# Causal attention: value products for two steps in a row, three probability buffers, tokens normalised in place

### What is the reference?

```python
def _L1_attn_ref(x, Wq, Wk, Wv, Wo):
    q = (x @ Wq.T).reshape(b, s, H, HD).transpose(0, 2, 1, 3)
    k = (x @ Wk.T).reshape(b, s, H, HD).transpose(0, 2, 1, 3)
    v = (x @ Wv.T).reshape(b, s, H, HD).transpose(0, 2, 1, 3)
    scores = jnp.einsum('bhqd,bhkd->bhqk', q, k) / jnp.sqrt(jnp.float32(HD))
    rel = (jnp.arange(s)[None, :] - jnp.arange(s)[:, None]).astype(jnp.float32)
    scores = scores - (alibi_slopes(H)[:, None, None] * rel)[None]
    scores = jnp.where(causal_mask[None, None], scores, -jnp.inf)
    attn = jax.nn.softmax(scores, axis=-1)
    out = jnp.einsum('bhqk,bhkd->bhqd', attn, v)
    return out.transpose(0, 2, 1, 3).reshape(b, s, d) @ Wo.T

x = x + _layernorm(_L1_attn_ref(_layernorm(x, axis=-1), Wq, Wk, Wv, Wo), axis=-1)
```

### Which lines change?

The probabilities get a third buffer, in the place of `x_in`. `mix` runs for two steps in a row, after the scores of every even step from step 2 on. In units after quads 1 and 2 of a batch the last two products of the earlier unit run behind the first scores of the next one, and the copy, the transposes and the division of that half move back by one step. The next tokens are loaded straight into `xn`, which shares its memory with `part_lo`, and are normalised there in place; their load waits for the last writer of `part_lo` instead of for the last normalisation.

```diff
--- before.py
+++ after.py
@@ -1429,8 +1429,9 @@
 
         ident, banks = k.ident, k.banks
 
-        x_in, x_out = k.x[:, 0:BT, :], k.x[:, BT:2 * BT, :]
-        prob = k.x[:, 2 * BT:, :].rearrange("p t e -> p (t e)").rearrange("p (a h n) -> p a h n", a=2, n=G)
+        PROBS = 3
+        x_out = k.x[:, 0:BT, :]
+        prob = k.x[:, BT:, :].rearrange("p t e -> p (t e)").rearrange("p (a h n) -> p a h n", a=PROBS, n=G)
         ROWS = P // SLOTS
         HEADS = SLOTS * QPAIRS
 
@@ -1510,6 +1511,10 @@
         def is_first(b):
             return isinstance(b, int) and b == 0
 
+        def ends_late(quad):
+
+            return quad in (1, 2)
+
         def schedule(eng, project_qk, project_v, attend, finish, settle):
 
 
@@ -1567,7 +1572,7 @@
 
                 def project_qk(b):
                     if is_first(b):
-                        sp.dma_start(grouped(x_in), tokens_of(b)).then_inc(s_x_in, 16)
+                        sp.dma_start(grouped(xn), tokens_of(b)).then_inc(s_x_in, 16)
                         sp.dma_start(rows_raw, consts["alibi"].rearrange("a s r q p n -> (a s r q p) n"))\
                           .then_inc(s_rows_raw, 16)
                         sp.dma_start(late_raw, consts["late_key"]).then_inc(s_late, 16)
@@ -1592,8 +1597,8 @@
 
                 def attend(unit, ahead, turned, norm, settled):
                     if norm is not None:
-                        wait_before(sp, s_xn, BT * norm)
-                        sp.dma_start(grouped(x_in), tokens_of(norm)).then_inc(s_x_in, 16)
+                        wait_before(sp, s_qk_lo, 8 * norm)
+                        sp.dma_start(grouped(xn), tokens_of(norm)).then_inc(s_x_in, 16)
                     if unit is not None and unit[1] == 2:
                         sp.dma_start(grouped(x_out), tokens_of(unit[0])).then_inc(s_x_out, 16)
                     if turned is not None:
@@ -1733,7 +1738,8 @@
                                              skip_group_check=True)
                         last.then_inc(s_m, 1)
 
-                    def mix(n):
+                    def mix(n, quad=unit and unit[1]):
+                        u = 4 * unit[0] + quad
                         qg, kt = S_STEPS[n]
                         at = first_query(n)
                         if kt >= GT * qg:
@@ -1749,12 +1755,12 @@
                                 pe.wait_ge(s_ctx, 2 * u)
                         for h in range(HEADS):
                             last = pe.matmul(banks[32 * h:32 * h + D + 1, PV_BANK + qg, at:G],
-                                             value[:, kt, quad * HEADS + h, :], prob[:, n % 2, h, 0:G - at],
+                                             value[:, kt, quad * HEADS + h, :], prob[:, n % PROBS, h, 0:G - at],
                                              start=kt == 0, stop=kt == GT * (qg + 1) - 1)
                         last.then_inc(s_pv, 1)
 
                     for n in range(STEPS):
-                        if n == 2 and unit is not None and quad:
+                        if unit is not None and quad and n == 2 + ends_late(quad - 1):
                             turn(b, quad - 1, 1)
                         if n == 5 and turned is not None:
 
@@ -1771,9 +1777,14 @@
                                 scores(n, h)
                             if ahead is not None:
                                 maxima(n, h)
-                        if unit is not None and n:
+                        if unit is not None and n == 0 and ends_late(quad - 1):
+                            mix(STEPS - 2, quad - 1)
+                            mix(STEPS - 1, quad - 1)
+                        if unit is not None and n and n % 2 == 0:
+                            mix(n - 2)
                             mix(n - 1)
-                    if unit is not None:
+                    if unit is not None and not ends_late(quad):
+                        mix(STEPS - 2)
                         mix(STEPS - 1)
 
                 def finish(b, more):
@@ -1875,11 +1886,11 @@
                         for h in range(HEADS):
                             i = HEADS * n + h
                             act.wait_ge(s_s, SCORES * u + i + 1)
-                            if h == 0 and not (isinstance(u, int) and u == 0 and n < 2):
-                                act.wait_ge(s_pv, STEPS * u + max(n - 1, 0))
-                            act.activation(prob[:, n % 2, h, 0:G - at], banks[:, S_BANK + i % BANKS, 0:G - at], ACT.Exp)\
+                            if h == 0 and not (isinstance(u, int) and u == 0 and n < PROBS):
+                                act.wait_ge(s_pv, STEPS * u + n + 1 - PROBS)
+                            act.activation(prob[:, n % PROBS, h, 0:G - at], banks[:, S_BANK + i % BANKS, 0:G - at], ACT.Exp)\
                                .then_inc(s_exp, 1)
-                        if n == 0 and quad:
+                        if quad and n == 0 + ends_late(quad - 1):
                             mixed_out(b, quad - 1, 1)
                         if n == 5:
                             mixed_out(b, quad, 0)
@@ -1912,7 +1923,7 @@
                 def token_stats(b, t):
                     if t == 0:
                         wait_before(dve, s_x_in, 16 * b + 16)
-                    dve.bn_stats(stats[:, t, :], x_in[:, t, :]).then_inc(s_stat, 1)
+                    dve.bn_stats(stats[:, t, :], xn[:, t, :]).then_inc(s_stat, 1)
 
                 def token_moments(b):
                     for t in range(BT):
@@ -1923,9 +1934,8 @@
                     dve.wait_ge(s_dev, b + 1)
                     dve.reciprocal(rstd[:], std[:]).then_inc(s_inv, 1)
                     dve.wait_ge(s_inv, b + 1)
-                    dve.wait_ge(s_xt, 4 * b)
                     for t in range(BT):
-                        dve.tensor_scalar(xn[:, t, :], x_in[:, t, :], moments[:, t, 0:1], rstd[:, t:t + 1],
+                        dve.tensor_scalar(xn[:, t, :], xn[:, t, :], moments[:, t, 0:1], rstd[:, t:t + 1],
                                           ALU.subtract, ALU.mult).then_inc(s_xn, 1)
 
                 def project_qk(b):
@@ -2000,7 +2010,7 @@
                                .then_inc(s_top_rows, 1)
                         if unit is not None:
                             b, quad = unit
-                            if n == 2 and quad:
+                            if quad and n == 2 + ends_late(quad - 1):
                                 normalise(b, quad - 1, 1)
                             if n == 7:
                                 normalise(b, quad, 0)
@@ -2093,7 +2103,7 @@
                         for h in range(HEADS):
 
                             wait_before(pool, s_exp, SCORES * u + HEADS * n + h + 1)
-                            tri = prob[:, n % 2, h, 0:P]
+                            tri = prob[:, n % PROBS, h, 0:P]
                             pool.affine_select(out=tri, in_=tri, pattern=[[1, P]], compare_op=ALU.is_ge,
                                                fill=0.0, base=0, channel_multiplier=-1).then_inc(s_causal, 1)
```

### What does the profiler show before the change?

How to read it: one execution, slowest core, us unless ns; L and a number is a source line. 1 busy time by engine, 2 the same in 40 slices (tenths; PEclk the granted TensorE clock), 3 DMA queues, 4 the chain that set the end, 5 groups by cost and what they waited for, 6 DMA issues and landing times. The chain is left out here.

```text
span 1772.3 us, 28367 instructions
## 1 busy us (share of the span) xinstructions
PE 1474.0 (83%) x8601; PEld 1072.0 (60%) x8601; DVE 1150.7 (65%) x2445; ACT 797.5 (45%) x1509; POOL 566.8 (32%) x765
## 2 busy tenths in 40 slices
PE   2887887757897999935989998999899998558997
PEld 2464545435686888924656665666666664346776
DVE  4678878673344666453977766776777671256886
ACT  2333333213454333221156655665566667445552
POOL 1341516044212555460112222222222223214664
PEclk9888878767898999967799999999999999858999
DMA  4000000009760000049424523452353210040001
GB/s 142 0 1 1 1 0 0 1 1 182 145 149 1 1 24 24 36 94 178 81 76 83 99 38 122 62 100 38 120 81 57 45 43 2 24 145 1 25 24 48
DMA packets 87544, 101.57 MB, mean 57 GB/s; under 512 B 51840, under 2 KB 66608, under 8 KB 85872
## 3 DMA queue, kind: packets, MB, share of 16 engines
q1 hardware_dynamic: 68314, 90.55, 22.1%
q10 hardware_dynamic: 17910, 8.67, 2.5%
q0 software_dynamic: 1184, 0.70, 0.6%
HBM read 68.82 MB, written 29.36 MB: 55 GB/s over the span
## 5 line engine op out<-in xcount | busy, mean ns | idle before, releaser
L1880 ACT ACTIVATE x<-banks 128x512 f32<-128x512 f32 (+3 forms) x768 | 337.7, 495 | 236.7 <-PE banks L1715 232.2
L1993 DVE TENSOR_REDUCE d_top<-banks 128x1 f32<-128x512 f32 (+3 forms) x512 | 270.5, 583 | 90.5 <-PE banks L1732 61.4
L2097 POOL TENSOR_SCALAR_AFFINE_SELECT x<-x 128x128 f32<-128x128 f32 x512 | 147.7, 292 | 559.2 <-ACT x L1880 547.9
L1715 PE MATMUL banks<-d_queries,d_keys 128*128 128x512 f32 (+3 forms) x768 | 294.3, 392 | 23.6 <-ACT x L1880 13.5
L1728 PE MATMUL banks<-d_keys,d_queries 128*128 128x512 f32 (+3 forms) x768 | 282.9, 377 | 22.1 <-DMA d_queries<-d_scratch 12.1
L1715 PEld LDWEIGHTS banks<-d_queries,d_keys 128*128 128x128 f32 x768 | 143.8, 190 | 136.4 <-ACT x L1880 101.9
L1728 PEld LDWEIGHTS banks<-d_keys,d_queries 128*128 128x128 f32 x768 | 151.9, 198 | 53.2 <-DVE d_top L1993 26.6
L1751 PE MATMUL banks<-x,d_value 128*17 128x512 f32 (+3 forms) x1536 | 161.2, 491 | 1.1 <-POOL x L2097 0.9
L1993 DVE TENSOR_REDUCE d_top_late<-banks 128x1 f32<-128x512 f32 (+3 forms) x256 | 112.4, 486 | 39.6 <-PE banks L1732 37.8
L1732 PE MATMUL banks<-d_late,d_ident_r 128*128 128x128 f32 x512 | 123.0, 241 | 0.0
L2439 POOL TENSOR_TENSOR f_square<-f_relu 128x512 f32<-128x512 f32 x64 | 85.4, 1359 | 84.5 <-ACT f_relu L2316 84.3
(11 more groups left out here) (358 smaller groups left out, 3496.3 us busy)
## 6 DMA issues: line engine op xcount, KB each, us to landing
d_keys<-d_scratch SPq DMA_DIRECT2D x93, 128.0 KB
d_queries<-d_scratch SPq DMA_DIRECT2D x93, 128.0 KB
x<-residual SPq DMA_DIRECT2D x8, 1024.0 KB, 7.6
d_scratch<-d_part_hi SPq DMA_DIRECT2D x32, 256.0 KB, 2.2
d_scratch<-d_part_lo SPq DMA_DIRECT2D x32, 256.0 KB, 3.1
c_raw_b<-in_L_ffn_fc_B_dram SPq DMA_DIRECT2D x20, 256.0 KB, 5.6
c_raw_a<-in_L_ffn_fc_A_dram SPq DMA_DIRECT2D x20, 256.0 KB, 3.7
x<-in_L_attn_x_dram SPq DMA_DIRECT2D x4, 1024.0 KB, 8.9
```

What stands on the lines that cost most here:

```text
L1715: pe.matmul(banks[:, S_BANK + (HEADS * n + h) % BANKS, 0:G - at], keys[:, quad, h, kt * P:(kt + 1) * P], queries[:, quad, h // SLOTS, qg * ...
L1880: act.activation(prob[:, n % 2, h, 0:G - at], banks[:, S_BANK + i % BANKS, 0:G - at], ACT.Exp)\
L1993: dve.tensor_reduce(out, banks[:, MAX_BANK + (HEADS * n + h) % BANKS, 0:width], AX_X, ALU.max, negate=True)\
L2097: pool.affine_select(out=tri, in_=tri, pattern=[[1, P]], compare_op=ALU.is_ge, fill=0.0, base=0, channel_multiplier=-1).then_inc(s_causal, 1)
```

### How fast was the old version?

| | |
|---|---|
| measured, median of 3 runs | 1775.18 us (1771.87 to 1781.15) |
| span of the profiled execution | 1772.3 us, mean granted TensorE clock 0.904 |
| TensorE matmuls, busy over the span | 1474.0 us (83%) |
| VectorE / ScalarE / GpSimd, busy over the span | 1150.7 us (65%) / 797.5 us (45%) / 566.8 us (32%) |
| exponentials of the causal attention (L1880), first and last start | 876.5 and 1522.8 us |
| value products (L1751), busy | 161.2 us, x1536 |

### Faster or slower?

Change in run time: +0.96%.

The changed kernel took 1788.1 us in the median of five runs (1784.22 to 1800.14), against 1775.18 us (1771.87 to 1781.15). The ratio is 1.0096, with a 95% interval of 1.0067 to 1.0125, which is about 17 us; the two medians lie 12.9 us apart. That the kernel is slower is clear, by how much is less so. The profiled execution is the fastest of the five: it took 1784.22 us with a span of 1782.5 us, 10.2 us more than the span before, at a mean granted clock of 0.907 (0.904 before).

A forecast was written before the change was run, and what follows sets the result against it. TensorE was taken to set the pace in the causal attention, so only its idle moments could shrink: 24 us saved at changes of kind minus 10 us of bank waits gives 14 us, so 1761 us, between 1743 and 1776.

The forecast's parts named there:

- the sum: Causal attention, 16 units: 24 us gained at changes of kind minus 10 us of bank waits, 14 us saved, so 1761 us.
- The gain: TensorE's changes between scores and value products: 80 fewer over the 16 units, at an estimated 0.3 us each, save 24 us.
- The bank waits: Score and maximum pairs in bursts of eight, three banks each: two waits of about 0.3 us per unit, 10 us lost.
- off the path: Loading and normalising the next tokens in place was said to lie off the path; no time was put on it.
- The late ends: Ends of the units of quads 1 and 2, moved into the next unit: said to hide at most a microsecond each.
- The strongest way to the other side: Adjacent products still pay the whole cost each, every burst waits 0.3 us for banks: 24 us lost, 1799 us; slower 0.12.

### Why was the prediction wrong?

The forecast was 1761 us, a gain; the kernel became slower, 1788.1 us against 1775.18, ratio 1.0096 [1.0067, 1.0125].

**The main cause was not in the sum.** A unit is one batch with four heads, in 12 steps. The sum weighed what a value product costs at its entry and exit, 24 us over the 16 units, against waits for score and maximum banks, 10 us. It put at nothing what each product that moved had covered. TensorE's transposes of a unit's finished first half need ScalarE's copy of it, and that copy comes after the exponentials of step 5. Before, the product of step 4 ran in that time. Paired, it runs after step 6, and TensorE stands idle at the transposes: 16.0 us in the attention instead of 1.7 us, and steps 5 and 6 of the 16 units took 13.2 us more. The kernel before, with only that product put behind the transposes, took 1791.23 us, ratio 1.0096 [1.0074, 1.0118], the whole loss of the change. In the changed kernel, the transposes put behind the pair brought 1780.91 us, ratio 1.0045 [1.0028, 1.0062]. The Trainium skill, "TensorE: Matmul & The Clock Gate", section "The mechanism", says that matmuls start and end strictly in program order. The trace agrees: in the 1.10 us of idle time before one of these transposes no score behind them started.

**Behind the wait the clock fell too, in two units.** In units 14 and 15 TensorE waited 1.46 us at the transposes, its granted clock then fell to half, 1.2 GHz instead of 2.4, and step 6 took 4.42 and 4.82 us at a mean of 0.66 and 0.65. In the changed kernel without late ends the same wait stands there, the clock stayed at 1.00, and the step took 3.43 and 3.44 us. With one step each of units 4 and 8 such falls made about 5 us of the 13.4 us by which the 16 units grew in the trace, an estimate from the same steps at full clock. That the wait alone makes the clock fall is not shown. The forecast had no term for the clock.

**The gain was there, but smaller than forecast.** The forecast took 0.3 us from each of 80 changes between scores and products, 24 us. A full pair saves 0.33 us where nothing waits (1.84 us instead of 2 x 0.98, and one entry and one exit of 0.1 us each). But where the two products differ in width and no new wait stands, in steps 9 and 10, a unit gained 0.21 us; and with the transposes moved and VectorE's division of the first half put behind step 8, steps 7 and 8 gained 0.26 us. At these rates (three pairs of mixed and two of full width in each unit) the 80 pairs are worth about 18 us, an estimate.

**The bank waits were there too, with another trigger.** The forecast gave back 0.6 us per unit because a burst of eight pairs of scores and maxima outruns the reductions. Steps 7 and 8 did take 0.39 us more in a plain unit. With VectorE's 0.7 us division of the first half moved from the middle of this burst to behind it, they took 0.26 us less than before the change; so the division made most of that wait. In steps 5 and 6 waits of 0.2 to 0.3 us for banks stood when the transposes had been moved, and these steps took 6.61 us against 6.63 before.

**The tokens were said to lie off the path.** Normalising them in place costs nothing that can be measured: three buffers and tokens in place with single products gave a ratio of 0.9998 [0.9975, 1.0020]. But their landing set a limit. Once the transposes had been moved, two units came to step 6 before the next tokens had landed and waited there: 6.95 and 8.90 us for that step instead of 4.97 and 5.12. With the load issued one unit earlier, and the transposes and the division moved, the steps took 5.30 and 5.28 us and the kernel 1772.4 us, ratio 0.9981 [0.9961, 1.0001].

**The late ends were expected to help a little.** These are the last pairs of eight of the 16 units, which run behind the first scores of the next unit. Without them the ratio was 1.007 [1.0038, 1.0103], not apart from the 1.0096 [1.0067, 1.0125] with them: no help can be measured.

**The strongest way to the other side** was named as 1799 us, by products that save nothing and bursts that wait everywhere. The side was right, the mechanism was not: pairs do save, and the largest loss was a wait for a copy, once in most units.

**What stays open.** With the transposes and the division moved and the load issued earlier, some 18 us of saving should show, and about 3 us do (ratio 0.9981 [0.9961, 1.0001], not apart from none). The one trace of that kernel, of its slowest execution (1781.02 us), shows three things that take from it. First, steps 5 and 6 still lacked their saving. Second, TensorE's granted clock fell to half in steps where it had stayed at full in the kernel before; five such steps, at a mean of 0.69 to 0.73, took 7.7 us more in total than the same steps at full clock in the kernel with the transposes moved alone. How often this happens in other executions is open: another one of the same kernel took 1764.11 us at a mean clock of 0.897, against 0.895 here. Third, in three units ScalarE loads the tables for a square root and back between step 3 and step 4. These units took 2.3 to 2.4 us more each than before; in each of them one of those five steps, step 2, makes 1.4 to 1.6 us of this. At full clock TensorE's idle time behind the table loads was 2.13 us in one of them, instead of 1.43 before. That the products had filled the time of the table loads (1.28 us each) is read from the timeline alone; it was not tried.

### What carries over to other kernels?

In a queue that runs in order, a piece of work that is moved also takes away the cover it gave to whatever stands behind it: before moving it, look in the timeline at the next instruction that waits for another engine, and ask what will now run in that wait. If work is paired, move its neighbours with it: the transposes behind the pair and the division behind the burst took the ratio from 1.0096 to 1.0013. A stretch that has been made faster then meets the next limit, here a load that had been just in time. And look at the granted clock behind each new wait: here some steps behind such waits ran at half of it.

### What did the runs show of the hardware?

Four value products of 17 columns side by side, 512 wide, cost TensorE 0.98 us, and two such sets in a row 1.84 us; the change from full-width matmuls to these and back costs about 0.1 us on either side.

Behind waits of TensorE its granted clock fell in some units and not in others with the same wait. With two waits of 0.7 and 0.9 us just before, step 2 of a unit took 6.06 us at a mean granted clock of 0.74 and 4.56 us at 1.00; behind a wait of 1.46 us, step 6 of a unit without maxima took 4.42 us at 0.66 and 3.43 us at 1.00.
